# Engines that wait for their first inputs in place of barriers between attention and experts

**Profile.** How to read it: one execution, slowest core, us unless ns; L and a number is a source line. 1 busy time by engine, 2 the same in 40 slices (tenths; PEclk the granted TensorE clock), 3 DMA queues, 4 the chain that set the end, 5 groups by cost and what they waited for, 6 DMA issues and landing times.

```text
span 489.5 us, 17030 instructions
## 1 busy us (share of the span) xinstructions
PE 393.9 (80%) x5413; PEld 306.8 (63%) x5414; DVE 332.9 (68%) x1255; ACT 214.0 (44%) x608; POOL 239.4 (49%) x378
## 2 busy tenths in 40 slices
PE   7699999997459999999389999898568999999000
PEld 3356666664338999996146655566466989998000
DVE  4577888886585666665348899987445666666592
ACT  3554444441704444441145544453244666666022
POOL 7213366666732455543103356665770444545266
PEclk9799999999568999999669999999669999999555
DMA  7967000000111222221300011000211222221611
GB/s 197 290 172 236 3 22 26 27 26 23 46 47 35 68 65 70 70 66 34 86 12 23 25 29 35 24 30 27 70 49 40 67 67 65 65 65 49 170 44 54
DMA packets 38672, 32.06 MB, mean 65 GB/s; under 512 B 6984, under 2 KB 32245, under 8 KB 38613
## 3 DMA queue, kind: packets, MB, share of 16 engines
q1 hardware_dynamic: 34069, 21.86, 16.0%
q0 software_dynamic: 4544, 9.41, 6.0%
HBM read 20.26 MB, written 10.99 MB: 64 GB/s over the span
## 4 chain that ended last, share of the span: by engine, by line
PE 50%; DVE 25%; issue 8%; POOL 7%; ACT 3%; DMA 2%; ACTq 1%; DVEq 1%; POOLq 1%; SPq 0%
PE bank L689 45%; DVE mx L1301 9%; PE bank L692 5%; POOL xg_rows L588 2%; DVE room L1375 2%; ACT room L1151 1%; DVE x L1286 1%; DVE mxp L1310 1%; DMA o_rows<-room,ids 1%; POOL wa L666 1%; ACTq L1148 1%; DVE mxp L1312 1%; DVE wa L1552 1%; DVE wa L1545 1%; DVEq L342 1%
## 5 line engine op out<-in xcount | busy, mean ns | idle before, releaser
L641 POOL DMA_INDIRECT o_rows<-room,ids x78 | 78.4, 1005 | 99.6 <-DVE room L1493 48.3
L689 PE MATMUL bank<-room 128*128 128x128 f32 x624 | 85.2, 281 | 2.7 <-ACT room L1151 2.1
L689 PE MATMUL bank<-wa,room 128*128 x624 | 83.0, 276 | 0.8 <-ACT room L1146 0.6
L689 PEld LDWEIGHTS bank<-room 128*128 128x128 f32 x624 | 77.2, 195 | 5.9 <-ACT room L1151 3.3
L689 PEld LDWEIGHTS bank<-wa,room 128*128 128x128 f32 x624 | 76.2, 192 | 1.4 <-issue 1.3
L588 POOL DMA_INDIRECT xg_rows<-xfa,slots x64 | 65.2, 1019 | 21.3 <-issue 19.6
L1301 DVE TENSOR_REDUCE mx<-bank 128x4 f32<-128x324 f32 x128 | 54.3, 487 | 22.2 <-PE bank L689 21.6
L1088 ACT ACTIVATE room<-bank 128x384 f32<-128x384 f32 x128 | 52.4, 496 | 26.6 <-PE bank L689 26.6
L1470 DVE COPY room<-wa 128x512 f32 x78 | 33.3, 427 | 37.1 <-issue 32.1
L1024 ACT ACTIVATE room<-bank 128x128 f32<-128x128 f32 (+1 forms) x110 | 31.1, 283 | 59.6 <-PE bank L692 59.6
L1151 ACT ACTIVATE room<-bank,b_cols 128x128 f32<-128x128 f32 x156 | 44.5, 369 | 28.2 <-PE bank L689 27.9
(11 more groups left out here) (191 smaller groups left out, 676.6 us busy)
## 6 DMA issues: line engine op xcount, KB each, us to landing
room<-xg_rows SPq DMA_DIRECT2D x78, 65.5 KB, 1.8
wa<-in_L_ffn_w SPq DMA_DIRECT2D x1, 2048.0 KB, 9.9
wb<-in_L_ffn_W SPq DMA_DIRECT2D x1, 2048.0 KB, 16.0
ob<-o_rows SPq DMA_DIRECT2D x32, 64.0 KB, 1.9
wb<-o_rows SPq DMA_DIRECT2D x6, 256.0 KB, 4.4
o_rows<-room,ids POOLq DMA_INDIRECT x78, 2.2
x<-in_x SPq DMA_DIRECT2D x4, 256.0 KB, 4.4
xg_rows<-xfa,slots POOLq DMA_INDIRECT x64, 2.4
```

The lines of the kernel that those rows point to most:

```text
L641: pool.indirect_dma_start(out=o_dram[l], in_=o_sb[t.slot(UN)][:, :], in_offset=None, out_offset=bass.IndirectOffsetOnAxis(ap=ids[t.slot(UN ...
L689: return pe.matmul(out_, lhsT, rhs, start=start, stop=stop)
```

**Starting point.**

- time, median of 3 runs: 494.58 us (492.57 to 496.5)
- the profiled execution: 491.53 us, its span 489.5 us
- TensorE busy, weight loads busy: 80%, 63% of the span
- VectorE, ScalarE, GpSimd busy: 68%, 44%, 49%
- first attention: ScalarE's copy of the first query, then the second normalised block: 13.45 us and 13.62 us; the first four value products at 14.41 us, the first scores at 17.72 us
- barrier ahead of the first experts: VectorE's value copies 142.53 to 146.34 us; the first tile's load goes out at 142.50 us, its transpose at 146.44 us
- GpSimd's scatters at the end of the first experts: 2.3 us from issue to landing (median)
- unread products after the first experts: 32, from 226.22 to 233.3 us
- granted clock of TensorE, 226 to 233, 233 to 240, 240 to 252, 252 to 258, 258 to 264 us: 1.00, 0.74, 0.50, 0.88, 1.00
- second experts: the first tile's load goes out at 369.29 us, its transpose starts at 371.20 us, and the last thing that it waited for was that load

**Task.**

```python
x = x + tanh(g_xattn[0]) * L0_xattn(layernorm(x), ctx)      # softmax(Q K^T / sqrt(8)) V Wo^T
x = x + tanh(g_ffn[0])   * L0_ffn(layernorm(x))             # top 2 of 8, gelu(x w1) w2, weighted
x = x + tanh(g_xattn[1]) * L1_xattn(layernorm(x), ctx, ctx) # the same with biases
x = x + tanh(g_ffn[1])   * L1_ffn(layernorm(x))             # top 2 of 8, relu(x W1 + b1) W2 + b2,
                                                            # then layernorm(t + t2) * gamma + beta
```

**Patch.** The semaphore `phase` and its drains go. Each engine waits, before the experts' or the second attention's first instruction, for semaphores that cover what it touches. SyncE waits for the landings of all scatters of the first experts. The 12 and 32 unread products become 12 and 44; the 4 and 4 unread products in steps 0 and 1 of the second attention become 2 and 0. ScalarE makes the second normalised block of either attention ahead of the first query's copy; in all other steps the order stays.

```diff
--- before.py
+++ after.py
@@ -280,11 +280,10 @@
 
         ld = {k: sem("ld_" + k) for k in
               ("x0", "x1", "x2", "x3", "ctx", "w0", "g0", "w1", "wa1", "wa2", "wb1", "wb2", "bias")}
-        phase = sem("phase")
         const = sem("const")
         own = {e: sem("own_" + e) for e in ("pool", "dve", "act", "pe")}
         told = {k: sem("m_" + k) for k in
-                ("wide", "ident", "rows", "keep", "less", "consts", "tg", "wT", "w", "mask", "ones", "woT", "woS", "late", "gate1", "gate1S",
+                ("wide", "ident", "rows", "keep", "less", "consts", "tg", "wT", "w", "mask", "ones", "woT", "woS", "late", "gate1", "gate1S", "cols",
                  "k0_0a", "k0_0d") + tuple(f"{k}{g}" for k in ("ctxT", "ctxS") for g in range(3)) + tuple(
                     f"{k}{l}_{g}" for l in range(2) for k, n in (("k", 3), ("kzd", 3), ("kza", 3))
                     for g in range(n)) + tuple(f"{k}{l}" for l in range(2) for k in ("count", "tiles", "gexp"))}
@@ -338,9 +337,6 @@
 
         block = ctx.enter_context(nc.Block())
 
-        def end_phase(eng):
-            eng.drain().then_inc(phase, 1)
-
         def apart(eng):
 
             eng.nop(nofuse=True)
@@ -481,7 +477,8 @@
 
                 sp.dma_start(xg_dram[e * REGION:e * REGION + P, :], zero_row[:, :]).then_inc(s_zero, 16)
             load_tiles(0)
-            sp.wait_ge(phase, 8)
+            for r in range(UN):
+                sp.wait_ge(s_os[0][r], 16 * len(range(r, NT, UN)))
             attention()
             hear(sp, "late")
             layers[1]["ex"].wait(sp, Step(B - 1))
@@ -652,12 +649,7 @@
 
             for l in range(2):
                 steps(attention(l), more if l == 0 else lambda s: None)
-                end_phase(pool)
-                pool.wait_ge(phase, 4 + 8 * l)
                 scatter_tiles(l)
-                if l == 0:
-                    end_phase(pool)
-                    pool.wait_ge(phase, 8)
 
 
             def finish(b):
@@ -767,8 +759,8 @@
                             vals(1, b, bank[3 + j])
 
                 def turn_next(s):
-                    if l == 1 and s < 2:
-                        unread(bank[2][:, :], 4)
+                    if l == 1 and s == 0:
+                        unread(bank[2][:, :], 2)
                     if s == B + 3:
                         pe.wait_ge(ld["wb1"], 16)
                         pe.wait_ge(ld["wb2"], 16)
@@ -980,6 +972,8 @@
                         ins.then_inc(S["m1"].sem, 1)
                     if tile_live(t2):
                         S["oc"].wait(pe, t2.back(2))
+                        if l == 0 and t2.i is None and t2.c == 0:
+                            pe.wait_ge(v_kept, 2 * B)
                         bk, e2 = bank[5 + t2.slot(2)], expert_of(t2)
                         for c in range(FC):
                             S["act"].wait(pe, t2, c + 1)
@@ -1007,13 +1001,16 @@
                 if l == 0:
                     pe.wait_ge(v_kept, B + 8)
                 unread(bank[4][:, :], 12)
-                end_phase(pe)
-                pe.wait_ge(phase, 4 + 8 * l)
+                hear(pe, f"tiles{l}")
+                if l == 0:
+                    for g in range(3):
+                        hear(pe, f"kza1_{g}")
+                else:
+                    pe.wait_ge(w_copied, 2 * E)
                 pipeline(pe, NT, 8, 2, experts(l))
                 if l == 0:
-                    end_phase(pe)
-                    unread(bank[4][:, :], 32)
-                    pe.wait_ge(phase, 8)
+                    unread(bank[4][:, :], 44)
+                    S["oc"].wait(pe, Step(NT - 1))
 
 
         @block.scalar
@@ -1088,8 +1085,18 @@
                     act.activation(probs[b.slot(2)][g][:, :], bank[(4, 5, 0, 1)[g]][0:M, 0:NC * T], ACT.Exp)\
                         .then_inc(S["ex"].sem, 1)
 
+                def normed(s):
+
+                    S["rs1"].wait(act, Step(s.c | 1))
+                    S["t1"].wait(act, s.back(2))
+                    r = s.slot(2)
+                    act.activation(xn[r][:, :], x[:, seq(s)], ACT.Identity, scale=rstd[:, 1, r:r + 1],
+                                   bias=rstd[:, 3, r:r + 1]).then_inc(S["xn"].sem, 1)
+
                 def step(s):
                     b1, b2, b3, b4 = (s.back(n) for n in (1, 2, 3, 4))
+                    if live(s) and s.c == 1:
+                        normed(s)
                     if live(b1):
 
                         S["q"].wait(act, b1)
@@ -1100,12 +1107,8 @@
                             ins = act.activation(q_s[b1.slot(2)][:, :], bank[5][:, NC * T:NC * T + P], ACT.Identity,
                                                  scale=SCALE, bias=bqs[:, :])
                         ins.then_inc(S["qe"].sem, 1)
-                    if live(s):
-                        S["rs1"].wait(act, Step(s.c | 1))
-                        S["t1"].wait(act, s.back(2))
-                        r = s.slot(2)
-                        act.activation(xn[r][:, :], x[:, seq(s)], ACT.Identity, scale=rstd[:, 1, r:r + 1],
-                                       bias=rstd[:, 3, r:r + 1]).then_inc(S["xn"].sem, 1)
+                    if live(s) and s.c != 1:
+                        normed(s)
                     if live(b2):
                         S["mt"].wait(act, b2)
                         S["st"].wait(act, b3)
@@ -1162,12 +1165,9 @@
                 if l == 1:
                     for g in range(6, 2 * E):
                         turn(g)
-                end_phase(act)
-                act.wait_ge(phase, 4 + 8 * l)
+                    hear(act, "cols")
+                    hear(act, "gate1S")
                 pipeline(act, NT, 8, 1, experts(l))
-                if l == 0:
-                    end_phase(act)
-                    act.wait_ge(phase, 8)
 
             for n, (lo, hi) in enumerate(L_GROUPS):
                 act.wait_ge(l_nq, n + 1)
@@ -1449,6 +1449,7 @@
                 tell(dve, f"tiles{l}")
                 if l == 1:
                     link(ts(r_col[:, :], t_ec[:, :], float(FC), None, ALU.mult))
+                    tell(dve, "cols")
                 hear(dve, f"gexp{l}")
                 wv_ = w01[:, :].rearrange("p (b k) -> p b k", k=2)
                 link(ts(gden[:, :], gexp[:, :], 1.0, None, ALU.add))
@@ -1511,16 +1512,15 @@
                     for b in range(8, B):
                         dve.wait_ge(v_made, B + (13 if b < 13 else B))
                         values_kept(b, bank[5 if b < 13 else 6][:, (b - 8) % 5 * NC * G * HD:])
-                end_phase(dve)
-                dve.wait_ge(phase, 4 + 8 * l)
-                if l == 1:
+                if l == 0:
+                    dve.wait_ge(ld["wa1"], 16)
+                else:
                     dve.wait_ge(ld["bias"], 16)
+                    dve.wait_ge(w_copied, E)
                 pipeline(dve, NT, 8, 2, experts(l))
                 if l == 0:
-                    end_phase(dve)
                     dve.wait_ge(ld["w1"], 16 * len(LATE))
                     late()
-                    dve.wait_ge(phase, 8)
                 else:
                     xv = x[:, :].rearrange("p (b d) -> p b d", b=B)
                     link(dve.tensor_tensor(xv, xv, bet[:, :].unsqueeze(1).to_broadcast([P, B, D]), ALU.add))
```

**Effect.**

| | before | with the change |
|---|---|---|
| median of 10 timed runs | 493.77 us (492.53 to 496.5) | 484.37 us (482.02 to 487.57) |
| the profiled execution | 491.53 us, span 489.5 us | 486.96 us, span 484.6 us |

The account below looks back on a forecast made before the run. The prediction took start-up chains, not any engine's throughput, to bound the kernel where the change acts. Its terms, 2.9 + 3.1 + 0.8 + 0.6 + 0.1 = 7.5 us, came off 494.6 us to give 487.1 us, range 484 to 491.

Parts of the forecast that it names:

- The load that waited for GpSimd's barrier: Between first experts and second attention: SyncE waits for the scatters' landings alone, so the first load goes out 2.9 us earlier.
- The opening of the second attention: Second attention's first steps: fewer unread products and the second normalised block made first bring the first scores 3.1 us earlier.
- time saved at a start moves everything behind it: Where the change acts, start-up chains bind rather than engine throughput, so time saved there moves all later work; no separate size.
- The first experts' start: After the barrier at the first experts, VectorE's 0.91 us of idle time for register and first copy now overlaps: 0.8 us.
- The first attention's opening: First attention's first steps: reordering, where the first value copies wait behind the second normalised block, gives 0.6 us.
- The second experts' start: At the second experts the first transpose waits for its load anyway, so only 0.1 us is gained.
- the clock would be at half through the opening: TensorE's clock in the second attention's opening: at half (0.50) before, and expected about the same after the change.
- a full clock: Second attention's opening: if the 44 unread products keep TensorE's clock full, another 1 to 2 us go.
- The other side: Opening: half clock six steps longer, about 1 us each; drain is landing latency; only reordering gains: about 497 us; no own chance.

**Why the prediction was right, and which terms were too small.**

Predicted were 487.1 us (484 to 491), measured 484.37 us, close to the lower end of the range. The direction and the places were right; the gain is 9.4 us (7.8 to 11.0) where the terms gave 7.5. Another 0.8 us of the distance is no matter of the terms: the kernel before took 493.77 us beside the changed one, and not the 494.58 us from which the sum was taken away.

The main cause is that two chains on which the whole core waited were shortened by about as much each. One was GpSimd's drain of 3.25 us between the last scatter's landing and the next load, the other the 3.35 us by which the second attention's first scores moved up. With the barriers removed alone the kernel took 0.9896 of the time before (490.5 us against 495.78 us), with the opening's order and unread products alone 0.9889 (489.6 us). Together they would be 2.15%, and the whole change measured 1.9%, so they add up within the intervals.

- **The load that waited for GpSimd's barrier, taken at 2.9 us: right in the sum, by two errors that cancel.** The prediction had the scatters landed by about 230.2 us and the load free to go then. The landing was seen at 229.7 us, and the barrier cost more: from the start of the last scatter to the first load of the second attention it was 5.72 us in every profile with the barrier (two of the kernel before, two of other variants) and 2.40 us in every one without it, 3.32 us less. Of that GpSimd's drain alone is 3.25 us, the same in all four profiles; it begins when the wait for the landing is over, and the load goes out 0.01 us behind its end. So the drain was neither the landing nor the instructions around it. Against that, the first block came 0.35 us later behind the load (7.51 us for 7.16 us; 7.16 to 7.34 us in the profiles with the barrier, 7.49 to 7.55 us in those without), which leaves 2.97 us. Why it came later was not tried.
- **The opening of the second attention, taken at 3.1 us: a little small.** With only the opening changed, the first scores came 2.82 us behind the first normalised block for 6.17 us, all at half clock: 3.35 us. The prediction also held that time saved at a start moves everything behind it. Here 2.1 to 3.2 us of the 3.35 were left at the row count that ends this attention's routing, against the two profiles of the kernel before.
- **The first experts' start, taken at 0.8 us: it was 1.1 us.** VectorE's first weights copy comes behind its value copies without a pause, and the transposes are done by then. From the row count to the table load for the first tile's gelu it takes 14.98 us for 16.10 and 15.98 us, and 14.97 us in the three other kernels without the barriers.
- **The first attention's opening, taken at 0.6 us: it was 0.9 us at the first scores.** Three kernels with the new order have them at 16.8 us for 17.7 us. In the changed kernel's own profile they come at 18.14 us: its clock was at half from 11.6 to 14.8 us, and four unread products took 1.91 us for 1.03 us, in a stretch where TensorE's instructions are the same. What arrives at the end is not shown: the row counts that end this attention's routing lie at 133.97 to 135.18 us in the four profiles with the old order and at 133.10 to 134.87 us in the four with the new.
- **The second experts' start, taken at 0.1 us: nothing.** From the row count to the first relu it takes 13.3 us with and without barriers, where the clock is full: the first load has to land first. In two profiles without barriers, that of the changed kernel among them, the clock fell to half in this stretch, and it took 14.1 and 14.2 us.

By these measured lengths the sum is 2.97 + 3.35 + 1.1 + 0.9 = 8.3 us in place of 7.5, at most, since two of the four are not shown to reach the end in full. The rest, 1.1 us or more, was not located.

**One statement behind the sum did not hold in the profile: that the clock would be at half through the opening "about the same after".** With the shorter wait and 44 unread products it stayed full until 243.7 us and first fell then, so the scores came 2.25 us behind the first block; in the steps behind them it gave part of that back, with eight products at 1.46 us in place of 0.83 us. The prediction had allowed for a full clock, at another 1 to 2 us. The profiles show less: at the first scores 0.57 us (2.25 us against 2.82 us with the opening alone at half clock), and from the first block to the row count 0.65 us (117.94 us against 118.59 us). And it is one execution: with 32 unread products in place of 44 the opening was at half clock, and the kernel took 0.9814 of the time before, for 0.981. The Trainium skill, "TensorE: Matmul & The Clock Gate", section "What's actually happening", says that the gate's monitor runs free of the kernel's start, so that one kernel has a varying number of slow products. The traces are in keeping with it: two kernels with the same 44 products and the same 2.33 us of idle time before the transpose took 0.30 us for it in one and 0.45 us in the other.

**The other side did not come, but a part of its mechanism did.** It was that fewer unread products leave the clock at half for several steps more, and that GpSimd's drain is the latency of the landing itself. In the changed kernel the clock was at half from 243.7 to 250.5 us, about a step, and the drain came behind the landing. With the products back at 4 and 4 the ratio was 0.9831 (0.9772 to 0.989) against 0.981 (0.9778 to 0.9843): if they save clock, it is not more than they cost.

**Still open** is what the clock is worth in the median. Raising the unread products from 32 to 62 in the kernel before kept the clock full in the profile and made the stretch from the second attention's first block to its row count 3.3 to 4.4 us shorter, but timed it gave 0.9981 (0.9941 to 1.0021), which leaves room for up to 2.9 us. With the barriers gone alone, the one profile (487.3 us) has the full clock and a stretch as short as the changed kernel's, though its ratio is 0.9896 against 0.981; the six slower of its ten executions were not profiled.

The timed executions say something on it that the profiles do not. Within one kernel the time goes with the mean granted clock: in 19 executions of the kernel before, those at 0.878 took 496.5 to 497.1 us and those at 0.895 took 492.9 to 493.0 us. The change raised the mean clock from 0.887 to 0.902 (12 executions). At 0.896 the changed kernel took 487.0 and 487.6 us, and at 0.900 it took 484.6 and 486.1 us where the kernel before took 492.9 us at 0.899. So at like clock it is 5 to 8 us faster, and some 1 to 4 us of the 9.4 go with the higher clock. That is an estimate, from executions timed on different occasions. It can't tell how far the change raised the clock itself, by taking out time at half clock (6.8 us of it around the opening in place of 17.1 us, in the two profiles).

**What to carry to other kernels.**

A drain on GpSimd behind software-driven scatters can cost more than the landing that it is meant to cover, 3.25 us here after the landing had been waited for: compare the landing with the first instruction behind the barrier, and let the one queue that needs the data wait for its semaphore. Where another wait of the barrier ends later, the drain costs nothing. In a pipeline's first steps, order an in-order engine's work by what the next engine is idle for, and take filler products out of the path of the first real ones. Then look how much of it arrives: of 3.35 us at the first scores 2.1 to 3.2 us were left at the row count. Where TensorE's clock changes in the opening, compare several kernels' stretches and timed medians, since one trace is one draw.

**What was not expected of the hardware.**

- A trace with the clock kept full is no evidence of a faster median: 3.3 to 4.4 us shorter in the profile, 0.2% (and not clear of nothing) in ten runs.
- After an identical burst and identical idle time (44 products, 2.33 us) the granted clock was full in one kernel and at half in the other. It had fallen at about 238.7 us, 2.2 us behind the burst's end, in the one, and not at all in the other.
- GpSimd's drain behind the scatters took 3.25 us in each of four profiles, beginning when their landing had already been waited for. Ahead of the two experts stages its drains took 6.5 to 6.6 and 6.8 to 6.9 us and were not what the barrier waited for longest: VectorE's value copies ended last ahead of the first, where the barrier cost 1.1 us, and TensorE's or VectorE's drain ahead of the second, where it cost nothing.
